# A fused cross-attention block: a group's scores stand two steps behind its last query chunk instead of four

## The edit

`score`, `value`, `out`, `x1t` and `ffn` each come two steps sooner. The loop begins at step 11 instead of 13 and has 40 steps as before. The second group's query chunks, `project(1, 4)` and `project(1, 5)`, and the turning of tiles 10 and 11, leave the opening and are done by steps 11 and 12. The reads of a group's queries stay at the same place behind their projection, ahead of its value read instead of behind it. In the opening the reads and loads of SyncE are in a new order.

```diff
-LAG = dict(ln1=0, turn=1, project=5, score=13, value=14, out=20, x1t=21, ffn=21)
+LAG = dict(ln1=0, turn=1, project=5, score=11, value=12, out=18, x1t=19, ffn=19)
...
         def tr_bank(t):
-            return {8: p_tx, 10: p_value, 11: p_out}.get(t, p_tr)
+            return {8: p_tx, 9: p_value}.get(t, p_tr)
...
# SyncE, a step of the loop
-                if s == FIRST + 2:
-                    read_v(1)
+                if s == FIRST + 1:
+                    read_k(1)
...
-                if n >= 3 * GROUP and n % GROUP == 0 and n // GROUP <= NG:
+                if n >= 2 * GROUP and n % GROUP == 0 and n // GROUP <= NG:
+                    read_q(n // GROUP - 1)
                     read_v(n // GROUP - 1)
-                    read_q(n // GROUP - 1)
...
# SyncE, the opening
-            for t in range(8, 12):
+            for t in range(8, 11):
                 load_x(t)
-            for t in range(8, 12):
+            for t in range(8, 10):
                 load_c(t)
             read_k(0)
+            load_c(10)
+            read_q(0)
+            load_x(11)
+            read_v(0)
+            load_c(11)
             load_x(12)
-            read_v(0)
-            load_x(13)
-            load_x(14)
-            read_q(0)
             load_c(12)
-            load_x(15)
-            load_c(13)
-            read_k(1)
-            load_c(14)
-            read_q(1)
+            for t in range(13, FIRST + AHEAD):
+                load_x(t)
...
# GpSimd, the opening
-            spreads1(8, 4)
-            for t in range(8, 12):
+            spreads1(8, 3)
+            for t in range(8, 11):
                 normal1(t)
             fill_k(1, 0)
             fill_k(1, 1)
-            spreads1(12, 1)
-            normal1(12)
...
# ScalarE: tile_hi, and the opening
-                    act.wait_ge(projected, 6 * (g - 1))
+                    act.wait_ge(projected, 6 * (g - 1) if g > 2 else place(0, 5) + 1)
...
-            keep_chunk(1, 4)
-            keep_chunk(1, 5)
...
# VectorE, the opening
-            statistics1(8, 4)
+            statistics1(8, 3)
             pair_lo(6)
             pair_lo(7)
-            statistics1(OPENED, 1)
             tile_parts(8)
             tile_parts(9)
             mean_abs()
-            tile_parts(10)
-            tile_parts(11)
...
# TensorE: values, turn_tile, and the opening
-                    pe.wait_ge(xc_lo, 11)
+                    pe.wait_ge(xc_lo, 10)
...
-                if t == 10:
+                if t == 9:
                     pe.wait_ge(w_ready, 3 * KC)
-                elif t == 11:
-                    pe.wait_ge(w_hi, 4)
                 else:
-                    pe.wait_ge(xc_lo, {8: 6, 9: 7, OPENED: 10}.get(t, t))
+                    pe.wait_ge(xc_lo, {8: 6, OPENED: 7}.get(t, t))
...
             turn_tile(8)
             turn_tile(9)
-            project(1, 4)
-            turn_tile(10)
             sum_abs()
-            project(1, 5)
-            turn_tile(11)
```

## What the kernel has to compute

```python
def attention(query, key, value, ...):                 # query: layernorm(x); key and value: ctx
    q = linear(query, wq, bq).reshape(B, L, 16, 16)
    k = linear(key, wk, bk).reshape(B, L, 16, 16)
    v = linear(value, wv, bv).reshape(B, L, 16, 16)
    scores = einsum('bhid,bhjd->bhij', q, k) / sqrt(16)
    out = einsum('bhij,bhjd->bhid', softmax(scores), v)
    return linear(out.reshape(B, L, 256), fo_w, fo_b)

scale = maximum(mean(abs(weight)), 1e-5)
w = clip(round(weight / scale), -1, 1) * scale
x = x + tanh(g_xattn) * attention(layernorm(x), ctx, ctx)
x = x + tanh(g_ffn) * einsum('bsi,oi->bso', layernorm(x), w)
```

## Baseline

| what | before |
|---|---|
| median of 3 runs | 237.57 us |
| the profiled execution's own time | 236.47 us |
| its span | 234.7 us |
| TensorE busy (PE) | 222.6 us, 95% |
| VectorE busy (DVE) | 171.4 us, 73% |
| ScalarE busy (ACT) | 91.3 us, 39% |
| GpSimd busy (POOL) | 113.9 us, 49% |
| granted TensorE clock, 36 to 48 us / nearly all the rest | 0.86 / 1.00 |
| transfer engines' busy share, 0 to 36 us / 60 to 72 us / 180 to 200 us | 0.95 / 0.95 / 0.55 |
| writing a query chunk / reading half a group's queries, median from issue to landing | 3.6 us / 4.1 us |
| scores of one tile to scores of the next, in the chain of waits, 42.02 to 47.65 us | 5.6 us |

### Its profile

One profiled execution on the slowest core, in us unless ns is written; L12 is line 12 of the kernel. 1 busy time (PEld: TensorE's weight loads), 2 busy tenths in 40 slices (PEclk: granted clock), 3 DMA queues, 4 the chain that ended last, 5 costly groups with the idle time before them and its releaser, 6 DMA issues.

```text
span 234.7 us, 7643 instructions
## 1 busy us (share of the span) xinstructions
PE 222.6 (95%) x2896; PEld 185.5 (79%) x2896; DVE 171.4 (73%) x449; ACT 91.3 (39%) x182; POOL 113.9 (49%) x252
## 2 busy tenths in 40 slices
PE   8889968999999999999999999999999999998993
PEld 8767847878878888888888888888888788787672
DVE  4768394569568866886788866775577888887994
ACT  3374551554444444444334453443433232232120
POOL 8884687435633553555445554322222235335553
PEclk9999997999999999999999999999999999999999
DMA  7799999995989878779796889569946862254651
GB/s 221 227 246 300 322 266 238 237 318 135 264 228 321 233 202 235 198 193 252 230 248 165 209 253 243 132 160 263 241 103 178 221 195 84 92 137 79 124 138 67
DMA packets 95732, 48.09 MB, mean 205 GB/s; under 512 B 77520, under 2 KB 91728, under 8 KB 95696
## 3 DMA queue, kind: packets, MB, share of 16 engines
q1 hardware_dynamic: 45200, 34.49, 51.3%
q10 hardware_dynamic: 50496, 13.11, 25.0%
HBM read 26.61 MB, written 20.97 MB: 203 GB/s over the span
## 4 chain that ended last, share of the span: by engine, by line
PE 81%; DVE 7%; DMA 4%; ACT 3%; issue 2%; ACTq 1%; SPq 0%; DVEq 0%
PE p_proj L975 26%; PE p_score L912 15%; PE p_value L946 13%; PE p_out L1060 7%; PE p_ffn L1078 5%; PE p_tr L1010 4%; PE p_tx L1043 4%; PE p_tx L927 4%; DVE x_t L821 3%; DMA scratch_q<-nat 2%; DMA q_z<-scratch_q 2%; ACT x_t L625 2%; PE p_proj L958 1%; DVE x_all L791 1%; DVE x_all L843 1%
## 5 line engine op out<-in xcount | busy, mean ns | idle before, releaser
L639 ACT ACTIVATE probs_t<-p_tx,half_bias 128x256 f32<-128x256 f32 x64 | 27.1, 476 | 49.2 <-PE p_tx L927 49.2
L491 POOL TENSOR_SCALAR var<-mv 128x1 f32<-128x1 f32 x32 | 7.1, 222 | 71.8 <-DVE mv L850 71.8
L912 PE MATMUL p_score<-k_z,q_z 128*32 128x64 f32 x1024 | 37.2, 298 | 3.1 <-DMA q_z<-scratch_q 3.1
L599 ACT ACTIVATE nat<-p_proj,bias_col 128x512 f32<-128x512 f32 x48 | 33.6, 701 | 12.4 <-ACT nat L599 6.1
L946 PE MATMUL p_value<-v_z,probs_t 128*32 128x68 f32 x1024 | 36.5, 295 | 0.5 <-ACT probs_t L639 0.5
L912 PEld LDWEIGHTS p_score<-k_z,q_z 128*32 128x32 f32 x1024 | 28.8, 144 | 8.5 <-DMA q_z<-scratch_q 3.3
L1060 PE MATMUL p_out<-wo_t,attn_in 128*128 128x256 f32 x128 | 32.9, 380 | 0.0
L625 ACT ACTIVATE x_t<-p_tx 128x256 fp32r<-128x256 f32 x32 | 12.3, 383 | 52.4 <-PE p_tx L1043 52.4
L946 PEld LDWEIGHTS p_value<-v_z,probs_t 128*32 128x32 f32 x1024 | 30.4, 126 | 1.1 <-ACT probs_t L639 0.7
L791 DVE SCALAR_TENSOR_TENSOR x_all<-p_ffn,gain,x_all 128x256 f32<-128x256 f32 x32 | 15.2, 476 | 19.6 <-PE p_ffn L1078 19.6
L975 PE MATMUL p_proj<-xc_t,wk_t 128*128 128x512 f32 x96 | 27.1, 422 | 1.9 <-DVE xc_t L764 1.9
(11 more groups left out here) (123 smaller groups left out, 341.7 us busy)
## 6 DMA issues: line engine op xcount, KB each, us to landing
scratch_k<-nat ACTq DMA_DIRECT2D x16, 256.0 KB, 5.2
scratch_v<-nat ACTq DMA_DIRECT2D x16, 256.0 KB, 4.5
k_z<-scratch_k SPq DMA_DIRECT2D x64, 64.0 KB, 2.6
scratch_q<-nat ACTq DMA_DIRECT2D x16, 256.0 KB, 3.6
v_z<-scratch_v SPq DMA_DIRECT2D x32, 128.0 KB, 3.2
q_z<-scratch_q SPq DMA_DIRECT2D x16, 256.0 KB, 4.1
out_x<-x_all SPq DMA_DIRECT2D x32, 128.0 KB, 2.2
c_in<-in_ctx SPq DMA_DIRECT2D x30, 128.0 KB, 3.7
```

The lines of the kernel that those rows point to most:

```text
L599: act.activation(to, src, ACT.Identity, bias=bias_col[:, c:c + 1]).then_inc(nat_ready, 1)
L639: act.activation(probs_t[:, e % 2, :, half, :], p_turn.rearrange("p (k i) -> p k i", i=HEADS), ACT.Exp, bias=half_bias[:, half:half + 1]). ...
L912: last = pe.matmul(cols[32 * sq:32 * sq + 32, s2, sl, :, :], q_z[:, g % 2, :, :, :].rearrange("p a i r -> p (a i) r")[:, :, r], k_z[:, g % ...
```

## Expected

TensorE was taken to bound the kernel, with matmuls 222.6 of the 234.7 us span. Opening 0, second group +0.5, last group +0.3 and tail -0.3 summed to +0.5 us: 238.1 us, range 236.2 to 240.0.

## On the chip

Change in run time: +1.8%.

The kernel became slower: 241.65 us, median of 4 runs (240.45 to 242.70), against 237.62 us beside it. The ratio is 1.0176, with a 95% interval of 1.0134 to 1.0219. (The ratios given here are not quotients of the two medians, and differ from them by up to 0.4%.) The profiled execution after is the slowest of its four (242.70 us, span 240.9 us), that of before took 236.47 us.

A forecast was written before the change was run, and what follows sets the result against it.

The forecast's parts named there:

- The work is unchanged, so only TensorE's idle time counts: Whole kernel: no work removed, loop stays 40 steps, so time moves only by TensorE's idle time, in three places.
- The opening costs about 0, since the first queries arrive between 31.4 and 33.5 us: Opening: TensorE runs dry at about 29.2 us; its 3.1 us wait stays if queries come at 32.3 instead of 36.1.
- The second group waits 0.5 us: Second group: query trip of 11.5 us against 11.3 us of cover from two 5.6 us steps; new wait about 0.5 us.
- The middle groups stay covered: Middle groups: steps of 6 to 7 us should keep the query trip covered, so no wait.
- The last group waits 0.3 us: Last group: two steps of 4.3 us against a trip of some 9 us, at medians 3.6 and 4.1; another 0.3 us.
- The shorter tail gives back 0.3 us: Tail: two steps without projections fewer, each with 0.14 us idle, so 0.3 us back.

## Review

### Why the prediction was wrong

The main cause of the slowdown: a group's queries go through DRAM between their projection and their scores, and neither the shortened opening nor two tail steps cover that trip any more. TensorE waits for queries 7.4 us instead of 3.1, and runs at half clock behind the longest waits. With the third and later groups taking the queries of two groups before, read a step earlier (other scores, so a probe and no remedy), the time fell from 241.65 to 239.37 us; with the moved chunks and tiles back in the opening to 238.45 us; with both to 236.38 us, below the 237.45 us of the kernel before beside it. The gains come close to adding up, and in the profile with both no score waits for queries.

The forecast was 238.1 us (236.2 to 240.0), measured were 241.65 us. Point by point:

- *The work is unchanged, so only TensorE's idle time counts.* The frame held for the matmuls, of which there are 2,896 in both. It failed in that a wait costs more than its length: TensorE's busy time grew by 1.7 us, because some matmuls behind the waits ran at half clock. The projection chunk behind the first wait took 2.56 us against 1.40 at full clock (and 2.10 in the kernel before, which also waited there), and the last group's output projection 1.71 us against 0.86. No term stood for it.
- *The opening costs about 0, since the first queries arrive between 31.4 and 33.5 us.* This is the step that failed most. They came at 34.4 us. The write did land early, at 28.7 us, but the read then took 5.07 us; with the 3.92 us of the kernel before the queries would have come at about 33.2 us, inside the range. Even that is later than the 32.3 us up to which the wait would have stayed as it was, so "about 0" needed the early half of the range. The wait grew from 3.10 to 4.92 us, plus some 0.7 us of half clock. TensorE ran dry at 29.5 us, as foreseen at 29.2. That it was the lack of filling work, and not the order of the loads, is shown by the run with the work back in the opening, in which the loads kept the new order but for two moved ahead of the query read: queries at 35.1 us, no earlier, a wait of 1.69 us, and 3.2 us gained. The Trainium skill says, in "DMA: Bandwidth & Descriptors", section "Issuing engines are not separate DMA queues", that transfers run on the same 16 engines and interleave whoever issues them. The trace fits, with those engines 0.99 busy from 30 to 36 us; no run here tells which transfer stretched the read.
- *The second group waits 0.5 us.* It did not wait; its scores began at 55.3 us straight behind the projection, with their read landed at about 55.0 us. The forecast's own terms, a trip of 11.5 us and a cover of 11.3, differ by 0.2 us and not by 0.5.
- *The middle groups stay covered.* Wrong for the third, by 0.74 us: the second half of its query read took 6.50 us. With the opening filled it took at most 4.2 us and this wait was gone. The other middle groups did not wait.
- *The last group waits 0.3 us.* The mechanism was right and the term too small. The write took 3.27 us, near the median of 3.6 in the profile of the kernel before, but the second half of the read took 5.55 us instead of the median 4.1. The wait was 1.77 us, with 1.1 us of half clock behind it. With a read of 4.1 us it would have been 0.3 us as forecast, but partly by luck: trip and cover were put at some 9 and 8.6 us, where the trace gives 11.1 and 9.3, so both were too short. The terms listed for the second group, with these two medians in them, add to 10.2 us and not 9.
- *The shorter tail gives back 0.3 us.* The turning of the scores waits 0.8 us instead of 1.3, at five steps instead of eight. So the only return is of that size: TensorE is nearly full in the tail, and two steps fewer of it hardly shorten the work.

Unforeseen was also a wait of 0.5 us for the feed-forward weights at 59.6 us, which stand in a step of the loop that comes sooner now. Not settled is why the query reads took 5.1 to 6.5 us in this kernel: with values read earlier the last one took 4.1 us, but so did, within 0.1 us, a read of older queries with the value reads behind it. The change also moved the query reads ahead of the value reads; no run undid that alone.

### What to carry to other kernels

The distance between a stage and what it feeds has to be counted in the shortest steps that it will meet, the opening and the tail, and with the slow end of each transfer's times, not with the median over a run. Where a tuned kernel's bounding engine is full, a shorter pipeline can only give back idle time; so add that up first (here 0.3 us forecast, 0.5 us measured) and hold it against what the lost cover can cost. When reads are put in another order on a queue that issues in order, ask what the first of them waits for: moving the value reads ahead of their own data cost 7 us.

### What was unexpected of the hardware

A wait of 1.77 us at the last group was followed, two microseconds after it ended, by a stretch at about half clock (0.61 from 204 to 208 us), while a wait of 1.95 us at the same place, in the kernel with the filled opening, was not (1.00 from 198 to 206 us). One profile of each does not tell whether the two kernels differ in this: over its ten executions the second had mean granted clocks from 0.978 to 0.993. A read of the same 256 KB from the same queue took between 3.2 and 6.5 us in the one profiled run of the changed kernel.
